# A state-space and feed-forward kernel on five engines: every step placed anew, and two C products moved from GpSimd to VectorE

## What was changed

The row of pass 0 in `C_ON_POOL` loses the products of blocks 1 and 7, which go to VectorE (two on GpSimd in place of four). The row of pass 8 gains two marks; `c_on_pool` is false for passes 7 and 8 whatever the table says. The rows of the passes between are unchanged. Nearly every number of `SLOT` is new; instructions and shapes are the same otherwise.

```diff
-C_ON_POOL = ((1, 1, 0, 0, 0, 1, 0, 1),
+C_ON_POOL = ((1, 0, 0, 0, 0, 1, 0, 0),
              (0, 0, 0, 0, 0, 0, 1, 0),
...
-             (1, 0, 0, 1, 0, 1, 0, 0))
+             (1, 0, 0, 1, 1, 1, 1, 0))
...
-    "log": (-76, -27, 60, 235, 312),
-    "delta": (-69, -14, 76, 238, 331),
-    "delta_u": (-69, -6, 80, 242, 337),
-    "times_b": (-103, -91, -37, -34, -24, -11, -6, 3, 40, 41, 51, 53, 70, 77, 85, 85, 114, 119, 119, 130, 135, 135,
+    "log": (-117, -30, 62, 234, 352),
+    "delta": (-117, -26, 76, 242, 358),
+    "delta_u": (-105, -26, 77, 248, 362),
+    "times_b": (-111, -87, -68, -63, -38, -23, -20, -6, 28, 30, 44, 48, 52, 53, 70, 88, 104, 112, 125, 143, 155, 161,
...
-    "c_pool": (-76, -57, -57, -57, -57, 8, 8, 46, 46, 46, 46, 46, 46, 46, 92, 92, 144, 144, 144, 144, 144, 180, 180,
+    "c_pool": (-64, -64, -64, -64, -64, 10, 10, 10, 10, 10, 10, 10, 10, 10, 100, 100, 157, 157, 157, 157, 157, 187,
...
-    "turn_x": (93, 160, 192, 291, 355, 404, 480, 565, 667),
+    "turn_x": (79, 142, 203, 274, 353, 427, 486, 601, 668),
...
-             365, 375, 375, 424, 432, 439, 442, 486, 486, 510, 510, 524, 526, 619, 646, 651, 666, 687, 689, 694, 703),
+             368, 374, 384, 437, 437, 447, 450, 493, 499, 509, 541, 559, 560, 633, 644, 667, 700, 707, 722, 728, 754),
...
-           368, 368, 373, 432, 432, 438, 457, 488, 493, 493, 497, 525, 534, 634, 644, 648, 667, 670, 673, 691, 707),
+           365, 369, 379, 444, 444, 465, 481, 501, 526, 531, 541, 553, 554, 607, 661, 674, 681, 701, 701, 727, 740),
...
-    "turn_h": (652, 659, 674, 684, 717, 744, 795, 795),
-    "keep_h": (695, 703, 718, 750, 773, 797, 806, 806),
-    "down": (149, 152, 191, 191, 302, 310, 379, 395, 396, 402, 459, 466, 534, 554, 695, 803),
+    "turn_h": (684, 693, 715, 725, 755, 757, 776, 777),
+    "keep_h": (685, 694, 717, 737, 808, 809, 812, 813),
+    "down": (140, 140, 201, 202, 288, 309, 391, 403, 408, 408, 484, 484, 571, 579, 731, 812),
```

More of the change, by code:

```diff
@@ L144 @@
              (0, 0, 1, 0, 1, 0, 1, 0),
[1 row of a table removed]
[1 row of a table added]
 BY_TANH = {2, 3, 4}
 SLOT = {
[L148 to L157, removed]
@@ L158 @@
-    "dt_more": (14, 14, 70, 207, 331),
-    "dt_ln": (-90, 20, 77, 214, 334),
-    "lost": (-90, -42, 53, 221, 310),
-    "log": (-76, -27, 60, 235, 312),
-    "delta": (-69, -14, 76, 238, 331),
-    "delta_u": (-69, -6, 80, 242, 337),
-    "times_b": (-103, -91, -37, -34, -24, -11, -6, 3, 40, 41, 51, 53, 70, 77, 85, 85, 114, 119, 119, 130, 135, 135,
[3 rows of a table removed]
-    "c_pool": (-76, -57, -57, -57, -57, 8, 8, 46, 46, 46, 46, 46, 46, 46, 92, 92, 144, 144, 144, 144, 144, 180, 180,
[3 rows of a table removed]
-    "seed_y": (-82, 88, 157, 233, 278, 333, 420, 465, 587),
@@ L190 @@
-    "route_w": (242, 302, 490, 576, 709),
-    "gate": (97, 117, 131, 133, 161, 165, 170, 174, 206, 208, 254, 258, 273, 289, 300, 318, 326, 353, 353, 357, 362,
-             365, 375, 375, 424, 432, 439, 442, 486, 486, 510, 510, 524, 526, 619, 646, 651, 666, 687, 689, 694, 703),
-    "tanh": (102, 114, 122, 130, 152, 172, 177, 192, 235, 241, 265, 265, 282, 300, 308, 325, 333, 343, 352, 360, 363,
-             367, 373, 378, 430, 434, 447, 456, 484, 486, 515, 515, 521, 521, 660, 662, 662, 693, 709, 743, 746, 759),
@@ L195 @@
-    "silu": (109, 113, 122, 131, 157, 177, 182, 195, 240, 245, 265, 268, 287, 303, 305, 326, 340, 349, 350, 367, 367,
[3 rows of a table removed]
[L199 to L204, removed]
@@ L205 @@
-    "turn_h": (652, 659, 674, 684, 717, 744, 795, 795),
-    "keep_h": (695, 703, 718, 750, 773, 797, 806, 806),
-    "down": (149, 152, 191, 191, 302, 310, 379, 395, 396, 402, 459, 466, 534, 554, 695, 803),
[L208 to L212, removed]
+    "make_a": (-113,),
@@ new lines @@
+    "constants": (-125,),
+    "conv": (-120, -108, -79, -78, -59, -58, 40, 46, 65, 77),
+    "conv_silu": (-131, -131, -84, -75, -54, -51, 27, 47, 52, 94),
+    "conv_u": (-6, 28, 35, 49, 81, 97),
+    "project_x": (-108, 30, 52, 176, 263),
+    "keep_x": (-119, -46, 42, 183, 289),
+    "project_dt": (-79, 37, 66, 180, 319),
+    "dt_abs": (-117, -1, 60, 199, 333),
+    "dt_exp": (-117, 5, 60, 203, 333),
+    "dt_more": (5, 5, 71, 207, 337),
+    "dt_ln": (-108, 14, 76, 212, 349),
+    "lost": (-120, -61, 60, 220, 305),
@@ new lines @@
+    "log": (-117, -30, 62, 234, 352),
+    "delta": (-117, -26, 76, 242, 358),
+    "delta_u": (-105, -26, 77, 248, 362),
+    "times_b": (-111, -87, -68, -63, -38, -23, -20, -6, 28, 30, 44, 48, 52, 53, 70, 88, 104, 112, 125, 143, 155, 161,
[3 rows of a table added]
+    "c_pool": (-64, -64, -64, -64, -64, 10, 10, 10, 10, 10, 10, 10, 10, 10, 100, 100, 157, 157, 157, 157, 157, 187,
[3 rows of a table added]
+    "seed_y": (-119, 97, 163, 233, 268, 354, 411, 479, 559),
+    "sum_half": (56, 71, 100, 131, 147, 183, 213, 253, 274, 324, 358, 386, 434, 481, 490, 568, 604, 630),
@@ new lines @@
+    "gate_y": (59, 70, 117, 135, 188, 202, 256, 266, 323, 334, 360, 385, 446, 461, 523, 529, 579, 587),
+    "gate_stats": (-130, -75, 157, 232, 435, 486),
+    "gate_aggr": (-122, -7, 162, 239, 437, 490),
+    "gate_power": (-123, -122, 170, 250, 437, 546),
+    "gate_silu": (-71, 30, 183, 256, 443, 516),
+    "turn_y": (73, 133, 184, 256, 335, 396, 484, 573, 639),
+    "add_y": (73, 139, 205, 278, 336, 393, 464, 549, 612),
+    "ffn_stats": (78, 142, 212, 281, 338, 396, 465, 552, 631),
+    "ffn_aggr": (78, 142, 223, 284, 339, 401, 465, 554, 644),
@@ new lines @@
+    "ffn_power": (59, 146, 237, 279, 327, 416, 473, 695, 723),
+    "ffn_norm": (84, 146, 231, 292, 358, 416, 476, 626, 660),
+    "turn_x": (79, 142, 203, 274, 353, 427, 486, 601, 668),
+    "keep_xt": (93, 149, 231, 293, 363, 425, 482, 645, 667),
+    "route": (205, 284, 490, 641, 692),
+    "top2": (235, 298, 491, 611, 693),
+    "route_exp": (237, 299, 494, 647, 726),
+    "route_w": (242, 300, 492, 654, 729),
+    "gate": (95, 104, 108, 129, 142, 145, 167, 179, 205, 219, 227, 253, 261, 283, 288, 310, 328, 339, 350, 353, 362,
+             368, 374, 384, 437, 437, 447, 450, 493, 499, 509, 541, 559, 560, 633, 644, 667, 700, 707, 722, 728, 754),
@@ new lines @@
+    "tanh": (107, 113, 116, 120, 156, 160, 178, 202, 238, 249, 260, 268, 276, 300, 311, 331, 340, 350, 359, 362, 367,
+             370, 379, 383, 430, 439, 446, 456, 496, 499, 502, 509, 521, 533, 659, 663, 668, 713, 713, 725, 782, 792),
+    "silu": (107, 113, 122, 126, 158, 163, 187, 201, 243, 252, 264, 279, 288, 301, 309, 331, 347, 355, 357, 358, 367,
[3 rows of a table added]
+    "keep_up": (128, 128, 128, 133, 133, 168, 184, 184, 184, 184, 184, 184, 184, 184, 184, 184, 184, 184, 184, 184,
+                369, 369, 374, 389, 389, 389, 454, 461, 461, 461, 461, 461, 461, 461, 461, 461, 461, 461, 461, 461,
+                461, 461),
@@ new lines @@
+    "hidden": (119, 123, 132, 135, 169, 175, 209, 214, 261, 265, 270, 278, 283, 284, 303, 321, 326, 342, 352, 360,
+               362, 375, 383, 414, 442, 443, 461, 464, 505, 513, 562, 576, 591, 639, 679, 680, 724, 730, 751, 765,
+               784, 784),
+    "turn_h": (684, 693, 715, 725, 755, 757, 776, 777),
+    "keep_h": (685, 694, 717, 737, 808, 809, 812, 813),
+    "down": (140, 140, 201, 202, 288, 309, 391, 403, 408, 408, 484, 484, 571, 579, 731, 812),
+    "add_down": (153, 226, 326, 414, 432, 484, 649, 764, 790),
@@ L213 @@
+    "turn_w": (222, 296, 508, 508, 508),
+    "keep_w": (247, 312, 500, 500, 500),
+    "weigh": (247, 254, 261, 267, 282, 289, 323, 335, 345, 351, 356, 363, 503, 506, 510, 513, 515, 526, 667, 679, 710,
+              723, 729, 742, 762, 770),
 }
```

## The program it belongs to

```python
def step(state, xs):
    d_t, B_t, C_t, u_t = xs
    dA = jnp.exp(d_t[..., None] * A)
    state = state * dA + (d_t * u_t)[..., None] * B_t[:, None, :]
    y_t = jnp.einsum('ben,bn->be', state, C_t)
    return (state, y_t)
...
x = x + _L0_xattn_ref(ctx_1024, _layernorm(x, axis=-1), ...)
x = x + _L0_ffn_ref(_layernorm(x, axis=-1), ...)
x = x + _L1_xattn_ref(ctx_1024, _layernorm(x, axis=-1), ...)
x = x + _L1_ffn_ref(_layernorm(x, axis=-1), ...)
```

## Baseline

| | before |
|---|---|
| median of 3 runs | 365.42 us |
| profiled execution, its own time | 365.09 us |
| span of that execution | 362.8 us |
| GpSimd (POOL) busy | 281.9 us (78%) |
| VectorE (DVE) busy | 293.7 us (81%) |
| ScalarE (ACT) busy | 240.6 us (66%) |
| TensorE (PE) busy | 310.2 us (86%) |
| share of POOL in the chain that ended last | 51% |
| share of PE in that chain | 17% |
| share of "issue" in that chain | 21% |

### Its profile

One profiled execution on the slowest core, in us unless ns is written; L12 is line 12 of the kernel. 1 busy time (PEld: TensorE's weight loads), 2 busy tenths in 40 slices (PEclk: granted clock), 3 DMA queues, 4 the chain that ended last, 5 costly groups with the idle time before them and its releaser, 6 DMA issues.

```text
span 362.8 us, 5496 instructions
## 1 busy us (share of the span) xinstructions
PE 310.2 (86%) x1712; PEld 225.2 (62%) x1712; DVE 293.7 (81%) x392; ACT 240.6 (66%) x507; POOL 281.9 (78%) x217
## 2 busy tenths in 40 slices
PE   3893784459999958798869999999999999999996
PEld 2651231226787527677448767778877878876685
DVE  1355499998999999889999788988998898997421
ACT  2498989895556999549645599455578568551421
POOL 0208999999999999979995999999998929841110
PEclk9998598598999996989998999999999999999999
DMA  6359847964872751054525420047331024000000
GB/s 233 121 147 220 332 117 181 342 232 112 192 124 55 177 87 40 2 135 98 116 67 124 99 70 1 2 109 163 77 88 32 0 61 115 2 1 31 2 0 29
DMA packets 33437, 37.48 MB, mean 103 GB/s; under 512 B 3288, under 2 KB 31768, under 8 KB 32640
## 3 DMA queue, kind: packets, MB, share of 16 engines
q1 hardware_dynamic: 33120, 36.87, 40.5%
q10 hardware_dynamic: 288, 0.26, 0.3%
HBM read 19.04 MB, written 1.31 MB: 56 GB/s over the span
## 4 chain that ended last, share of the span: by engine, by line
POOL 51%; issue 21%; PE 17%; DVE 4%; DMA 3%; ACT 2%; SPq 1%; POOLq 0%; ACTq 0%; DVEq 0%
POOL ring L1214 28%; POOL ring L1227 9%; POOL hid L1234 5%; PE hp L703 3%; PE gen L708 3%; PE gen L742 2%; PE gen L703 2%; POOL rstd L1243 2%; PE yps L657 2%; POOL val L515 2%; DMA hid<-in_proj_t 2%; PE gen L625 2%; POOL val L526 2%; POOL val L530 2%; POOL val L520 1%
## 5 line engine op out<-in xcount | busy, mean ns | idle before, releaser
L1214 POOL TENSOR_TENSOR ring<-spread,bcrep 128x1024 f32<-128x1024 f32 (+2 forms) x72 | 151.8, 2125 | 3.1 <-PE yps L657 2.3
L866 ACT ACTIVATE hp<-spread,par 128x256 f32<-128x256 f32 (+2 forms) x288 | 115.1, 442 | 32.3 <-DVE ring L1018 26.1
L1011 DVE TENSOR_TENSOR_SCAN hp<-hp,ring 128x1024 f32<-128x1024 f32 (+2 forms) x54 | 106.7, 1975 | 13.2 <-POOL ring L1214 8.9
L708 PE MATMUL gen<-xnt,w 128*128 128x256 f32 x264 | 65.1, 401 | 2.4 <-DVE th L1075 0.9
L708 PEld LDWEIGHTS gen<-xnt,w 128*128 128x128 f32 x264 | 50.8, 198 | 14.9 <-issue 2.6
L1234 POOL TENSOR_TENSOR hid<-th,upc 128x512 f32<-128x512 f32 (+2 forms) x31 | 36.0, 1167 | 30.7 <-DVE upc L1089 13.7
L1018 DVE TENSOR_TENSOR ring<-hp,bcrep 128x1024 f32<-128x1024 f32 (+1 forms) x54 | 57.2, 1060 | 0.9
L657 PE MATMUL yps<-ring,par 128*32 128x256 f32 (+1 forms) x576 | 33.9, 379 | 17.4 <-POOL ring L1227 9.7
L1011 DVE TENSOR_TENSOR_SCAN ring<-hp,ring 128x1024 f32<-128x1024 f32 x18 | 41.1, 2284 | 5.2 <-POOL ring L1214 5.0
L1227 POOL TENSOR_TENSOR ring<-ring,bcrep 128x1024 f32<-128x1024 f32 x18 | 42.5, 2361 | 0.3 <-DVE ring L1011 0.2
L657 PEld LDWEIGHTS yps<-ring,par 128*32 128x32 f32 x576 | 18.4, 114 | 32.5 <-issue 21.2
(11 more groups left out here) (127 smaller groups left out, 410.9 us busy)
## 6 DMA issues: line engine op xcount, KB each, us to landing
spread<-val SPq DMA_DIRECT2D x112, 128.0 KB, 2.5
bcrep<-bc_rows SPq DMA_DIRECT2D x32, 256.0 KB, 6.6
w<-w_t SPq DMA_DIRECT2D x3, 1408.0 KB, 8.9
spread<-val SPq DMA_DIRECT2D x32, 64.0 KB, 2.0
xs<-x SPq DMA_DIRECT2D x2, 512.0 KB, 7.6
wg<-w_gate_t SPq DMA_DIRECT2D x1, 1024.0 KB, 5.9
wu<-w_up_t SPq DMA_DIRECT2D x1, 1024.0 KB, 7.7
wd<-w_down_t SPq DMA_DIRECT2D x1, 1024.0 KB, 9.5
```

What stands on the lines that cost most here:

```text
L708: last = nc.tensor.matmul(ps[:, a * L:(a + 1) * L], w[:, k, c * P:(c + 1) * P], tokens(p)[:, k, :], start=(k == 0), stop=(k == KX - 1))
L866: ins = nc.scalar.activation(states(hp[k % 2][:], p, n)[:, m, :], spread[:, g, 0, h, 0:n], ACT.Exp, scale=aneg[:, a:a + 1])
L1011: nc.vector.tensor_tensor_scan(by_b if c_on_pool(k) else tile, tile, by_b, 0.0, ALU.mult, ALU.add)\
L1214: ins = nc.gpsimd.tensor_tensor(to, spread[:, g, 1, h, 0:n].unsqueeze(1).to_broadcast([P, NM, n]), rows_bc(p, 0), ALU.mult)
```

## Measured

Faster: a run takes 0.53% less time than it did.

| | before | after |
|---|---|---|
| median, 22 executions each | 366.25 us | 364.54 us |
| lowest to highest | 363.67 to 368.94 us | 362.58 to 366.83 us |
| ratio, 95% interval | | 0.9947 (0.9925 to 0.9970) |
| profiled execution, its own time | 365.09 us | 362.96 us |
| span of that execution | 362.8 us | 361.2 us |

The change makes the kernel 0.53% faster by the ratio, some 1.9 us; the two medians are 1.7 us apart. The scatter of the times, over 4 us for either kernel, is larger than the gain. Here are the two groups of the page of after that answer to the earlier trace rows, and its shares of the chain that ended last.

The account below looks back on a forecast made before the run. GpSimd was taken to bound the kernel over most of its length, TensorE from 280 us on. Of 4.7 us freed, 2.3 us were taken off, leaving 2.4 us gained: 363.0 us, range 359.5 to 367.5.

Parts of the forecast that it names:

- the share: Pass 0: two products with C (blocks 1 and 7) leave GpSimd for VectorE; GpSimd could reach 280 us up to 4.7 us sooner.
- 4.7 us from GpSimd: GpSimd's full stretch: two products with C of pass 0 at 2.36 us each leave it.
- gave VectorE 2.4 us: VectorE takes the two products with C of pass 0 at 1.2 us each in full form, some 2.4 us.
- VectorE's gap of 5.42 us: Before the scan at 43.18 us VectorE idles; block 1's product fits there, bringing the next times_b up to 2.4 us sooner.
- Block 7's the same again: Pass 0: moving block 7's product with C brings the next times_b and delta chain up to 2.4 us sooner too.
- the new order: Last two passes: gate, up, turn_h and down reordered, costing or giving a microsecond or two, with no row to price it.
- The forecast's rival: Tail: VectorE or TensorE waits in order for late inputs, two 2.4 us waits, about 368 us; chance of slower 0.30.
- took off 2.3 us: Behind pass 0 VectorE is nearly full and TensorE sets the end, so about half of 4.7 us arrives.
- the sum of 4.7 - 2.3 us: Whole kernel: GpSimd's freed time less what does not arrive, a net gain of 2.4 us.

## Review

### Why the prediction was right, and where it was not

The time was forecast at 363.0 us, 2.4 us below the 365.42 us known then, and faster as the likeliest case. Measured were 364.54 against 366.25 us, ratio 0.9947 (0.9925 to 0.9970), some 1.9 us. Direction, range and size hold. The main reason given for it does not: the share was to win, and it wins nothing by itself. (Scans are counted from 0 here, 72 in all, eight to a pass, so scan 8 opens pass 1.)

- **What moves.** The forecast took 4.7 us from GpSimd and gave VectorE 2.4 us. The page after shows 4.7 us (42.5 to 37.8 us in the products with C) and 2.5 us (57.2 to 59.7 us). Right.
- **Where VectorE has room.** The forecast said that block 1's product fits into VectorE's gap of 5.42 us in front of the scan at 43.18 us. It does: it runs at 37.15 us, and that scan (scan 2) starts at 38.29 us. Right for block 1. "Block 7's the same again" is not borne out: from scan 2 to scan 8 the kernel after takes 3.9 us longer than the one before.
- **What wins it.** The forecast had the share as the cause of up to 4.7 us, and called the new order something without a price, a microsecond or two either way. This is the step that failed. With the share moved alone, and every order as before, the kernel took 367.48 against 366.49 us, ratio 0.9999 (0.9961 to 1.0038), and 364.46 against 364.19 us when both had most of the scatter taken out by one more wait on GpSimd. GpSimd's next product with B stood behind a step of the delta chain that waits for ScalarE, and VectorE had 2.4 us more to do.
- **What the order does with the old share.** With the old share in the new order the kernel was slower, 369.95 us, ratio 1.0059 (1.0017 to 1.0101), and with the new order from pass 1 on alone too, 370.31 us, ratio 1.0091 (1.0053 to 1.0129). Each trace has one wait of 4.5 to 4.8 us at the seam of passes 0 and 1, behind a product with C that GpSimd makes too late for the new order. The forecast's rival had such waits in the tail. There the kernel after does lose 2.0 us, from scan 63 to scan 71, with VectorE idle 1.3 us longer, but it wins about as much just before and behind that stretch.
- **Why only half arrives.** The forecast took off 2.3 us because VectorE is nearly full behind pass 0 and TensorE sets the end. The lead of 4.9 us at scan 2 is already down to 1.0 us at scan 8, inside pass 0: VectorE waits 1.37 and 1.02 us for ScalarE's exponentials and makes one product more. The forecast left ScalarE out, which worked 18.98 of the 20 us from 20 to 40 us before the change and 19.77 us after it. The lead then grows again in pass 1, to 3.2 us at scan 15, which the forecast did not have. That the sum of 4.7 - 2.3 us came near the measured gain is luck. In the profiled execution 2.1 us more are lost within one instruction of the routing weights on VectorE, a tensor_scalar that took 2.43 in place of 0.34 us and ended as the GpSimd product did that started with it. But that is scatter which the kernel before has too: with one more wait on GpSimd, which keeps its product from starting there, the times are 362.23 and 364.19 us, 1.96 us apart, much as without it.

**The main cause of the measured outcome:** the two products with C on VectorE and the new order of all engines, together; with the scatter reduced in both kernels by one wait, they take 362.23 against 364.19 us, 1.96 us less. The share alone wins nothing (364.46 us). The share with the new order in pass 0 alone takes 363.45 us, between 361.49 and 367.25 us, which is not clear of 364.19 us: three products with B in a row bring scan 2 from 43.18 to 38.29 us, but of the lead of 4.9 us only 1.0 us is left at scan 8. The larger part, about 1.2 us by the medians, comes with the new order of the later passes. The stretch from scan 8 to scan 15 takes 30.78 us in the trace before and 28.65 us after. With the new share and the new order in pass 0 alone it takes 30.54 us, as GpSimd there has 2.9 us less work than before but waits 2.39 us for a mean and a variance from VectorE, which the new order makes earlier. That this one placement makes the difference is argued from the traces and not tested by itself. The new order with the old share, its product with C well placed, was not run, so what the order is worth without the share stays open.

### What to carry to other kernels

A work share and the order that goes with it are one change: freed time on an engine that issues in order is worth something only when the instruction behind it is ready, so look at what stands next in the queue before pricing a move, and test the share alone and the order alone. Look also at the third engine that must deliver: here the scans that GpSimd no longer held up waited for ScalarE. Where times scatter over even levels, compare the same short instruction in two traces before comparing medians: here one wait on GpSimd, which moved its product from 161.51 to 161.82 us, took 1.0 us off the median of before and left differences of 2 us readable. The starts of a repeated instruction, subtracted between two traces, show in one table where a lead is won and lost; busy shares hide it. Follow that lead past the place where it is won: here 4.9 us at scan 2 were 1.0 us six scans later.

### What was not expected of the hardware

- A small VectorE instruction that starts with a GpSimd product can be held until that product ends: 2.43 in place of 0.34 us (tensor_scalar, 128x128), 2.46 in place of 0.43 us (tensor_tensor with both inputs in SBUF), and 1.39 in place of 0.17 us (a cast of 4 columns). The profile counts the held time as busy time of VectorE, not as a wait, so 2.1 and 1.2 us of VectorE's 298.4 us in after are one tensor_scalar and one cast that stood still.
- The scans and the products with C on VectorE, in their full form and with one operand from PSUM, ran beside GpSimd's products all through the kernel and were never held: 2.26 to 2.30 and 1.21 to 1.23 us each.
- The recorded starts do not tell which of the two will wait when they are this close: GpSimd's product started 0.01 us behind VectorE's tensor_scalar by the records of after and still held it, and at the same distance behind a tensor_tensor in before it was GpSimd's that took 0.3 us longer.
